# Ternary weight preparation moved from the projection phase into the graph convolutions, with an adjacency ring of ten one-tile blocks

## What was changed

`project` loses the ternary preparation. `gcn` gets it, two pieces to a group of target tiles: the quantization of a group's share runs on VectorE behind the bias additions of that turn, its transposes on TensorE and copies on ACT one group later, its loads and stores on the SP queue between the adjacency transfers. The weights' buffers are 4 instead of 2, and its loops are written out. The adjacency ring becomes 10 buffers of one source tile (250 KB for a wide group) instead of 3 of five tiles.

```diff
 def project(...)
-            ternary.loads_and_stores(sp)
...
-            ternary.quantize(dve)
...
-            ternary.place(act)
...
-            ternary.transpose(pe)
...
-def gcn(nc, sb_in, layers, dis, adj_d, g_d, part_d, x2_d, x3_d):
-
-    NG, NL, AR = len(GROUPS), len(layers), 3
-    pieces = NL * NG * Q
+def gcn(nc, sb_in, ident, layers, dis, adj_d, g_d, part_d, x2_d, x3_d, w_gate, w_up, w_down, wT_d):
+
+    NG, NL, AR = len(GROUPS), len(layers), 10
+    pieces = NL * NG * NT
...
-        ring = sb("adj", [P, AR, Q, 4 * T], F32R)
+        ring = sb("adj", [P, AR, 4 * T], F32R)
...
+        def share(G):
+            return range(2 * G, min(2 * G + 2, len(ternary.pieces))) if G >= 0 else ()
...
+            def consumed(G, block):
+                if block < NT - 1:
+                    sp.wait_ge(used, (NT - 1) * G + block + 1)
+                else:
+                    sp.wait_ge(agg, KT * (G + 1))
...
                 if n >= AR:
-                    G0, q0 = divmod(n - AR, Q)
-                    if q0 < Q - 1:
-                        sp.wait_ge(used, (Q - 1) * G0 + q0 + 1)
-                    else:
-                        sp.wait_ge(agg, KT * (G0 + 1))
-                sp.dma_start(ring[:, n % AR, :, 0:w].bitcast(F32), adj_d[G % NG][:, q * Q:(q + 1) * Q, :]).then_inc(a_in[n % AR], 16)
+                    consumed(*divmod(n - AR, NT))
+                sp.dma_start(ring[:, n % AR, 0:w].bitcast(F32), adj_d[G % NG][:, block, :]).then_inc(a_in[n % AR], 16)
...
             for k in range(KT):
                 load_weights(0, k)
+            for G in range(2):
+                for n in share(G):
+                    ternary.load(sp, n)
...
-                    for q in range(Q):
-                        if Q * G + q + AR < pieces:
-                            load_adjacency(Q * G + q + AR)
-                        if g == NG - 1 and not last and q < 3:
-                            load_parts(L, q, NT * L + GROUPS[NG - 2][0])
+                    for s in range(NT):
+                        if NT * G + s + AR < pieces:
+                            load_adjacency(NT * G + s + AR)
+                        if g == NG - 1 and not last and s in (4, 9, 14):
+                            load_parts(L, s // Q, NT * L + GROUPS[NG - 2][0])
                     if g and not last:
                         store_parts(L, g - 1)
                     if g and last:
                         store_out(g - 1)
+                    for n in share(G - 1):
+                        ternary.store(sp, n)
+                    for n in share(G + 1) if G else ():
+                        ternary.load(sp, n)
...
         @block.tensor
-                    if s % Q == Q - 1 and s < NT - 1:
+                    if s < NT - 1:
                         t.then_inc(used, 1)
...
                     aggregate_group(L, g)
                     if g:
                         dense_group(L, g - 1)
+                    for n in share(NG * L + g - 1):
+                        ternary.transpose(pe, n)
                 dense_group(L, NG - 1)
...
         @block.scalar
                     evict(L, g)
                     if g and L < NL - 1:
                         rectify(L, g - 1)
+                    for n in share(NG * L + g - 1):
+                        ternary.place(act, n)
...
         @block.vector
             split_weights(0)
+            ternary.clear(dve)
             for L in range(NL):
                 for g in range(NG):
                     evict(L, g)
                     if g:
                         add_bias(L, g - 1)
+                    for n in share(NG * L + g):
+                        ternary.quantize(dve, n)
                 add_bias(L, NG - 1)
...
 class Ternary:
     PG = 4
+    BUFS = 4
...
+    def transpose(self, pe, n):
+        r = n % self.BUFS
+        pe.wait_ge(self.quantized, n + 1)
+        if n >= 2:
+            pe.wait_ge(self.placed, n - 1)
+        for g in range(self.pieces[n][3]):
+            t = self.nc.tensor.transpose(self.ps[:, n % 2, g * P:(g + 1) * P], self.w[:, r, g * P:(g + 1) * P],
+                                         self.ident[:])
+        t.then_inc(self.turned, 1)
```

More of the change, by code:

```diff
@@ L181, in build @@
         project(nc, sb_in, ident, eps, x, acc, e9, Wq, bq, Wk, bk, Wv, bv, k_d, v_d,
-                addr, pair, slots_d, slot_src, slot_dst, w_gate, w_up, w_down, wT_d,
-                landed[0])
+                addr, pair, slots_d, slot_src, slot_dst, landed[0])
         adjacency(nc, sb_in, ident, slot_src, slot_dst, bucket, adj_d)
@@ L189, in build @@
         graph.close()
-        gcn(nc, sb_in, ((W1, b1), (W2, b2), (W3, b3)), dis, adj_d, g_d, part_d, x2_d, x3_d)
+        gcn(nc, sb_in, ident, ((W1, b1), (W2, b2), (W3, b3)), dis, adj_d, g_d, part_d, x2_d, x3_d, w_gate, w_up, w_down,
+            wT_d)
         swiglu(nc, sb_in, ident, eps, wT_d, x3_d, out)
@@ L448, in project @@
 def project(nc, sb_in, ident, eps, x, xq, e9, Wq, bq, Wk, bk, Wv, bv, k_d, v_d,
-            addr, pair, slots_d, slot_src, slot_dst, w_gate, w_up, w_down, wT_d,
+            addr, pair, slots_d, slot_src, slot_dst,
             scattered):
@@ L480, in project @@
         x_in = [sem("p1_x_in0"), sem("p1_x_in1")]
-        ternary = Ternary(nc, sem, sb, ph, ident, w_gate, w_up, w_down, wT_d)
         block = ph.enter_context(nc.Block())
@@ L1692, in gcn @@
         w_in, s_out, x2_in, o_out = ([sem(f"g_{n}{b}") for b in range(2)] for n in ("w_in", "s_out", "x2_in", "o_out"))
+        ternary = Ternary(nc, sem, sb, ph, ident, w_gate, w_up, w_down, wT_d)
         block = ph.enter_context(nc.Block())
+        def share(G):
+            return range(2 * G, min(2 * G + 2, len(ternary.pieces))) if G >= 0 else ()
         def first_x(i):
@@ L1699, in _ @@
         def _(sp):
+            def consumed(G, block):
[3 more added lines that the diff above has]
+                    sp.wait_ge(agg, KT * (G + 1))
             def load_adjacency(n):
-                G, q = divmod(n, Q)
+                G, block = divmod(n, NT)
                 w = width(G % NG)
                 if n >= AR:
-                    G0, q0 = divmod(n - AR, Q)
-                    if q0 < Q - 1:
-                        sp.wait_ge(used, (Q - 1) * G0 + q0 + 1)
-                    else:
-                        sp.wait_ge(agg, KT * (G0 + 1))
-                sp.dma_start(ring[:, n % AR, :, 0:w].bitcast(F32), adj_d[G % NG][:, q * Q:(q + 1) * Q, :]).then_inc(a_in[n % AR], 16)
+                    consumed(*divmod(n - AR, NT))
+                sp.dma_start(ring[:, n % AR, 0:w].bitcast(F32), adj_d[G % NG][:, block, :]).then_inc(a_in[n % AR], 16)
             def load_x0(i):
@@ L1736, in load_parts @@
             def load_parts(L, q, stored):
[L1737 to L1741, removed]
+                consumed(NG * L + NG - 1, q * Q + Q - 1)
                 sp.wait_ge(s_out[0], 32 * ((stored + 1) // 2))
@@ L1798, in _ @@
                         load_x2(1)
+            ternary.stored(sp)
             sp.wait_ge(o_out[0], 16 * ((NT + 1) // 2))
@@ L1806, in aggregate_group @@
                 for s in range(NT):
[L1807 to L1811, removed]
+                    n = NT * G + s
+                    pe.wait_ge(a_in[n % AR], 16 * (n // AR + 1))
+                    if s % Q == 0 and L and g == 0:
+                        pe.wait_ge(xq_in[s // Q], 32 * L)
                     if G == 0:
@@ L1818, in aggregate_group @@
                             t = nc.tensor.matmul(psA[:, f, 0:w], xs[k][0:T, s, f * P:(f + 1) * P],
-                                                 ring[0:T, n % AR, s % Q, 0:w],
+                                                 ring[0:T, n % AR, 0:w],
                                                  start=(s == 0 and k == 0), stop=(s == NT - 1 and k == 1))
@@ L1963 @@
     PG = 4
+    BUFS = 4
     def __init__(self, nc, sem, sb, ph, ident, w_gate, w_up, w_down, wT_d):
         self.nc, self.ident = nc, ident
-        self.runs = [(w_gate, wT_d[0], 0, KT, FT), (w_up, wT_d[1], 0, KT, FT)]
-        self.runs += [(w_down, wT_d[2], g, min(self.PG, FT - g), KT) for g in range(0, FT, self.PG)]
-        self.pieces = sum(r[4] for r in self.runs)
+        runs = [(w_gate, wT_d[0], 0, KT, FT), (w_up, wT_d[1], 0, KT, FT)]
+        runs += [(w_down, wT_d[2], g, min(self.PG, FT - g), KT) for g in range(0, FT, self.PG)]
+        self.pieces = [(w, to, g0, groups, m) for w, to, g0, groups, count in runs for m in range(count)]
         wide = self.PG * P
-        self.w, self.wT = sb("t_w", [P, 2, wide]), sb("t_wT", [P, 2, wide])
+        self.w, self.wT = sb("t_w", [P, self.BUFS, wide]), sb("t_wT", [P, 2, wide])
         self.up, self.down = sb("t_up", [P, wide]), sb("t_down", [P, wide])
@@ L1976, in __init__ @@
         self.ps = ph.enter_context(nc.psum_tensor("t_ps", [P, 2, 512], F32))
[L1977 to L2009, removed]
@@ L2011, in quantize, with load @@
-    def quantize(self, dve):
```

(67 more changed lines are left out.)

## What the kernel has to compute

```python
x = x + L0_gnn(layernorm(x), edge_index, ...)      # graph attention
x = x + L0_ffn(layernorm(x), ...)                  # nibble arithmetic
x = x + L1_gnn(layernorm(x), edge_index, ...)      # three graph convolutions
x = x + L1_ffn(layernorm(x), w_gate, w_up, w_down) # SwiGLU with ternary weights

def _gcn_layer(x, row, col, norm, W, b, n):        # relu between the layers
    h = x @ W
    msg = h[row] * norm[:, None]
    return segment_sum(msg, col, num_segments=n) + b

def _quantize_weight(w, group_size):               # group_size = 128
    o, i = w.shape
    wg = w.reshape(o, i // group_size, group_size)
    scale = mean(abs(wg), axis=-1, keepdims=True) + EPS
    return (clip(round(wg / scale), -1.0, 1.0) * scale).reshape(o, i)

def _bitlinear(x, w):
    return einsum('bsd,fd->bsf', x, w + (_quantize_weight(w, 128) - w))
```

## The kernel as it stood

| what | value |
|---|---|
| time, median of 3 runs | 4775.8 us (4772.86 to 4782.66) |
| the profiled execution, its own time | 4762.75 us |
| its span | 4761.0 us |
| TensorE busy | 3539.8 us (74%) |
| VectorE busy | 2318.0 us (49%) |
| first and last scatter of the edges (GpSimd) | 211.6 and 828.8 us |
| read-back of the slots issued | 832.5 us |
| first and last transpose of ternary weights starts | 466.3 and 682.4 us |
| aggregation products (L1818) start, first and last | 2973.6 and 4065.8 us |
| TensorE waits for adjacency blocks, 2960 to 4100 us | 4 waits, 124.3 us in total, the longest 88.3 us |
| TensorE waits for VectorE there | 1.8 us |
| TensorE busy from 3020 to 3380 us | 353.52 of 360 us |
| VectorE busy from 3020 to 3380 us | 52.58 of 360 us |
| TensorE busy from 3740 to 3820 us | 66.5 of 80 us |
| issue of the third and the fourth adjacency transfer | up to 2968.1 us, and 3008.6 us |
| DMA from 2966 to 2990 us | 313 GB/s |

### One profiled run, no edit

How to read it: one execution, slowest core, us unless ns; L and a number is a source line. 1 busy time by engine, 2 the same in 40 slices (tenths; PEclk the granted TensorE clock), 3 DMA queues, 4 the chain that set the end, 5 groups by cost and what they waited for, 6 DMA issues and landing times. The chain is left out here.

```text
span 4761.0 us, 60994 instructions
## 1 busy us (share of the span) xinstructions
PE 3539.8 (74%) x15690; PEld 2511.4 (53%) x15692; DVE 2318.0 (49%) x4004; ACT 1147.8 (24%) x2812; POOL 1490.7 (31%) x1453
## 2 busy tenths in 40 slices
PE   0298110666888876778776792899999899599999
PEld 0286100333444433444444321789789789589988
DVE  9744850787999986666658404211111111322221
ACT  0000000354555543334331231111111100222121
POOL 0165776000777767777773200000000000000000
PEclk9999555898999998999998895999999999799999
DMA  3132310133777775666661003545545644301100
GB/s 125 43 85 80 83 54 1 58 162 132 209 208 208 208 179 146 172 179 188 177 161 50 15 0 140 186 145 207 204 143 195 218 148 145 121 25 34 39 24 22
DMA packets 239680, 585.32 MB, mean 123 GB/s; under 512 B 39113, under 2 KB 96073, under 8 KB 230363
## 3 DMA queue, kind: packets, MB, share of 16 engines
q1 hardware_dynamic: 152027, 340.18, 20.8%
q0 software_dynamic: 87552, 243.78, 18.3%
HBM read 469.38 MB, written 114.46 MB: 123 GB/s over the span
## 5 line engine op out<-in xcount | busy, mean ns | idle before, releaser
L1818 PE MATMUL psA<-adj,x_hi 125*128 125x500 f32 (+1 forms) x2100 | 772.8, 368 | 124.7 <-DMA adj<-adj_d 124.3
L1818 PE MATMUL psA<-adj,x_lo 125*128 125x500 f32 (+1 forms) x2100 | 770.9, 367 | 0.0
L1125 PE MATMUL att_ps<-att_msg,att_oh 128*125 128x512 f32 x928 | 462.6, 622 | 184.0 <-DVE acc L1143 143.1
L922 POOL DMA_INDIRECT krows<-k_d,landeddex x464 | 442.1, 953 | 482.7 <-issue 457.3
L922 POOL DMA_INDIRECT att_rows<-v_d,att_index x464 | 538.8, 1161 | 146.8 <-issue 139.1
L994 PE MATMUL psQ<-acc,ohT 125*128 x928 | 457.6, 616 | 88.0 <-DVE prod L1008 83.3
L1818 PEld LDWEIGHTS psA<-adj,x_hi 125*128 125x128 f32 x2100 | 398.0, 190 | 176.0 <-DMA adj<-adj_d 125.7
L515 POOL DMA_INDIRECT slots_d<-stage_pair,stage_addr x416 | 417.9, 1005 | 149.1 <-issue 136.1
L1818 PEld LDWEIGHTS psA<-adj,x_lo 125*128 125x128 f32 x2100 | 397.7, 189 | 46.5
L1105 DVE TENSOR_TENSOR att_msg<-att_rows,e 128x1024 f32<-128x1024 f32 x232 | 285.0, 1228 | 265.7 <-DMA att_rows<-v_d,att_index 261.7
L1908 DVE TENSOR_TENSOR z_lo<-psA,z_hi 128x500 fp32r<-128x500 f32 (+1 forms) x84 | 46.5, 616 | 719.0 <-ACT z_hi L1864 719.0
(11 more groups left out here) (395 smaller groups left out, 6512.3 us busy)
## 6 DMA issues: line engine op xcount, KB each, us to landing
adj<-adj_d SPq DMA_DIRECT2D x60, 1250.0 KB, 5.5
adj<-adj_d SPq DMA_DIRECT2D x45, 940.0 KB, 4.8
adj_d<-slab SPq DMA_DIRECT2D x4, 6250.0 KB, 17.1
adj_d<-slab SPq DMA_DIRECT2D x3, 4700.0 KB, 15.7
member<-key_d SPq DMA_DIRECT2D x8, 1664.0 KB, 19.7
hi_d<-st_hi SPq DMA_DIRECT2D x50, 256.0 KB, 2.1
lo_d<-st_lo SPq DMA_DIRECT2D x50, 256.0 KB, 2.4
x_hi<-hi_d SPq DMA_DIRECT2D x10, 1280.0 KB, 7.1
```

The lines of the kernel that those rows point to most:

```text
L922: nc.gpsimd.indirect_dma_start(buf[:, u % RING, h * D:(h + 1) * D], None, rows_d, bass.IndirectOffsetOnAxis(ap=index[:, u // RING, col:col ...
L1125: t = nc.tensor.matmul(ps[0:T, b, 0:D], oh[:, b, h, :], rhs, start=(h == 0), stop=(h == 1))
L1818: t = nc.tensor.matmul(psA[:, f, 0:w], xs[k][0:T, s, f * P:(f + 1) * P], ring[0:T, n % AR, s % Q, 0:w], start=(s == 0 and k == 0), stop=(s ...
```

## On the chip

The edit hardly moved the run time (+0.42%).

The kernel after took 4797.15 us (median of 6 runs, 4788.26 to 4803.53) where the kernel before took 4774.64 us (6 runs, 4772.38 to 4782.66) on the same chip: 22.5 us more, ratio 1.0042, 95% interval 1.0028 to 1.0057. It is slower, by about half of the 47 us that were forecast.

The account below looks back on a forecast made before the run. The prediction took the scatter to bound the projection phase and TensorE the convolutions. It summed -7 + 30 + 2 + 2 * (8 + 4) = +49 us, less a few for overlap, to 4822 us, range 4795 to 4850 us.

Parts of the forecast that it names:

- what the projection phase gives back: Projection phase: GpSimd's scatter rounds take 36.0 us alone against 37.2 beside ternary work; removing it from some six gives -7 us.
- transposes in TensorE's full queue: Convolutions: 132 ternary transposes at about 0.23 us each, in a full TensorE queue, cost +30 us.
- quantization at the two layer boundaries: Layer boundaries: two pieces of 6.6 us between bias additions delay TensorE's last dense tile and what follows, about 8 us each.
- the ring's loss of depth, at the start and the two boundaries: Convolutions: 10 tiles instead of 15, TensorE runs out 9 us earlier; +2 us at the start, +4 at each boundary, rest hidden.
- the price of a transpose: Projection phase reading: four transposes took 1.11 us, following each other at about 0.23 us; used for 132 in the convolutions.
- The faster case: Small blocks remove most of 36 us of ring waits, scatter gains far over 7 us; about 4760 us; faster by over 0.2%: 0.07.

## Afterwards

### Why the direction was right and the size was not

The change made the kernel slower, 4797.15 against 4774.64 us, because the convolutions grew by 48.5 us where TensorE is the bound and the projection phase gave back only 14. Of the 48.5 us, 21.9 come from the ring: with the ring of ten one-tile blocks alone the stage (the time from the first to the last start of an aggregation product) took 1114.1 us instead of 1092.2. The other 26.6 us (1140.7 - 1114.1) come with the ternary work. End to end the same parts are +12.0 us for the ring alone and -14.9 us for leaving the ternary work out, which leaves 22.5 - 12.0 + 14.9 = 25.4 us for the ternary work in its new place; each of the three numbers has an interval of 7 to 8 us to either side. The forecast was +47 us.

The mechanisms of the forecast are all in the traces, and each of its four terms has the wrong size:

| term of the sum | forecast, us | measured, us |
|---|---|---|
| what the projection phase gives back | -7 | -14.3 |
| transposes in TensorE's full queue | +30 | +13.3 |
| quantization at the two layer boundaries | +16 | +4.4 |
| the ring's loss of depth, at the start and the two boundaries | +10 | +21.9 |
| other ternary work in the convolutions | none | +8.9 |
| sum | +49 | +34.2 |

The step that failed most is the price of a transpose. It was read where TensorE ran at the lower clock, and 16.7 us of the forecast come from it. Next is the step by which quantization's delay of the chain to the next layer adds to that chain: 11.6 us too much, because another wait already lay there. That the sum of the measured terms is 34 us and the medians differ by 22.5 us is told at the end of this section.

**The projection phase is bound by the scatter: right; what it gives back: 7 us forecast, 14 us measured.** Six rounds of the scatter took 227.7 us beside the ternary work and 213.4 us without it. The forecast compared three rounds beside the work (37.2 us each) with three after it (36.0 us each). But the ninth and the fourteenth round take 37.8 us by themselves where the others take 35.1: in the kernel before the fourteenth ran from 723.21 to 760.98 us, without ternary work. It lay in the sample after the work, and none such lay in the sample beside it, so the gap looked like 1.2 us a round where it was 2.1. The cause of the gap is VectorE: without the arithmetic of the quantization, but with all its transfers, transposes and copies, the kernel took 4754.1 us, 13.5 us less than before, and an indirect DMA took 958 ns of GpSimd instead of 1043. In the trace of the kernel before, 12.2 of the 13.0 us above 958 ns lie in the 65 indirect DMAs that overlap a tensor_tensor instruction. The Trainium skill (GPSIMD Engine Reference, Specifications) has the rule: GpSimd's SBUF interfaces are shared with VectorE, with contention from VectorE instructions in a two-port mode or with two SBUF inputs. The trace agrees for those with two SBUF inputs, by 1145 ns against 967; that they alone are the cause is read from overlaps and was not shown by a run.

**Transposes in TensorE's full queue: 30 us forecast, 13.3 us measured.** There are seventeen shares, of 0.79 us each where they hold eight transposes. The forecast took the 0.23 us between two transposes from the projection phase, where TensorE had little to do (37 of 223 us): from 460 to 683 us its granted clock was 0.50, 1.2 GHz. In the convolutions it was 1.00, 2.4 GHz, and the same transposes followed each other at 0.1 us. The Trainium skill (TensorE: Matmul & The Clock Gate, What's actually happening) describes these two states, the idle one the lower; the rows agree. The price had to be read at the clock of the place where the work arrives.

**Quantization at the two layer boundaries: 16 us forecast, 4.4 us in the stage measured.** The mechanism is in the trace: TensorE waited 8.65 and 8.97 us for its accumulator. But with no ternary work in the last group of a layer both waits were gone and the stage was only 4.4 us shorter, and the kernel took 4797.49 us. The step that failed is that a delay of the chain adds to its length. The chain already had a wait of 9.02 us in it, a tile held by the store of an earlier one behind a feature load, and quantization ran under it: TensorE's waits at both boundaries together are 34.3 us with it and 34.7 us without it. What it costs is the clock. After the two waits for VectorE the granted clock was 0.50, 18 dense products followed each other at 0.43 us instead of 0.23, and the dense products together took 197.4 us where they took 193.2 us without quantization there.

**The ring's loss of depth: 10 us forecast, 21.9 us in the stage measured.** The picture was right: the ring holds five tiles (9.1 us of TensorE's work) less, and small blocks land sooner (2.7 us instead of 5.5). The forecast let overlap hide most of the rest, without a row for it, and gave the start 2 us and each boundary 4 us. With the ring alone each of the three waits grew by 4.2 to 4.7 us, and the groups of 375 nodes got new waits of 4.6 us in all, a term that the forecast did not have. Depth alone costs 30.4 us with one-tile blocks (1114.1 against 1083.7) and 37.4 us with blocks of five (1129.6 against 1092.2); the grain gives 8.5 us back at full depth.

**The rest of the ternary work in the convolutions: not in the forecast, about 9 us.** With the ternary work there, but not in the last group of a layer, the stage took 22.2 us more than with the ring alone (1136.3 against 1114.1). The transposes are 13.0 us of it, and waits are 8.5 us: 2.0 at the start, where four weight loads stand in the queue ahead of the eleventh adjacency block (1.9 us to issue them), 3.3 at the boundaries, 2.9 in the narrow groups. The wait at the start differs by 2.9 us between the two kernels with ternary work, with the same code up to there, so single waits say little. That the loads and stores of the pieces, between the adjacency transfers, make them was not tried apart.

For the convolutions the forecast of 56 us (30 + 2 + 24) was thus close to 48.5 by luck: transposes and boundaries were too dear, the ring too cheap, and the rest was missing. The faster case, in which small blocks remove the ring's waits, did not come, though with fifteen of them the kernel took 4759.21 us, 11.8 us less than before: the change paid for the ternary buffers with the depth.

**What stays open.** The stage grew by 48.5 us and the phase gave back 14, which makes 34 us, while the medians differ by 22.5 us (13 to 27 by the interval); with the ring alone it is 21.9 us in the stage and 12.0 us (4 to 19) end to end. A part of it has a place: with one-tile blocks the first aggregation product started 1.5 to 2.5 us sooner after the last product of the phase before (85.79 us with the ring alone, where it was 88.31), which the stage does not count. The stages come from one profiled execution each, and the one of the kernel before took 4762.75 us, 12 us less than its median. Six scatter rounds beside the projections took about 240 us in some kernels and 250 in others, with the same code (250 in the trace before and 240 in the trace after, 10 us that aren't the change's), and the span from the read-back to the convolutions lay between 2138 and 2159 us; such swings are as large as the gap, but that they make it was not shown. Of the 4.2 us by which the part after the aggregation is longer, 3.9 us are two waits at the start of the next phase (27.7 and 22.7 us, where they were 25.6 and 20.9); why is open.

### What to carry to other kernels

Before buffers of a prefetch ring are given away, ask where its queue is held up, and count how much work the ring holds at those places: ten tiles instead of fifteen cost 30 us here, while cutting the blocks small was a gain. Read the price of work that moves at the clock and beside the neighbours of the place where it goes to, and over enough repetitions. And a delay put into a chain that waits for something else anyway costs less than its length: look for the wait that it covers.

### What was not expected of the hardware

- The scatter's first six rounds, beside the projections, last about 240 or about 250 us, from kernel to kernel, with the same code there; the next six, without VectorE's work, took 213.2 to 214.7 us in four kernels.
- An indirect DMA of the scatter takes 958 ns of GpSimd and about 0.3 us between two, and beside VectorE's quantization 1043 ns on average, single ones up to 1.45 us. Nearly all of that falls on those that overlap a tensor_tensor with both inputs in SBUF (1145 ns); for the others, most of them beside tensor_scalar or tensor_reduce, it was 967 ns.
- Two transfers of 1280 KB issued between small stores made a tile wait 8.8 to 9.9 us for its store at four layer boundaries of two kernels; the same kind of store lands in 2.3 to 2.4 us by the median.
- A wait of 9 us of TensorE had a price behind it: the granted clock was 0.50 after it, and the next 12 and 6 dense products came at 0.43 us instead of 0.23.
